# Row maxima and their shift columns one step earlier, with three operand buffers, in a Macaron attention kernel

## Chip, cores and metric

The kernel runs on one core of a Trainium2 chip. The metric is the device time of one execution in microseconds. A core has a matrix engine (PE), a vector engine (DVE), an activation engine (ACT), a general one (POOL) and SP, which here only issues DMAs; each runs its own instructions in order and they meet through semaphores.

## What is computed

The input x has 32 sequences of 256 tokens with 128 features. The block adds half of a mixture of experts, then attention, then half of the same mixture of experts again. Each token goes to 2 of 12 experts; eight of them are real (128 to 256 to 128), four only give the token back.

```
x = x + 0.5 * ffn(layernorm(x))
x = x + attn(layernorm(x))
x = x + 0.5 * ffn(layernorm(x))

attn: Q, K, V = 16 heads of 8 from x @ W.T + b
      scores = Q K^T / sqrt(8) + prior_lambda * gaussian_mask(256)
      out = softmax(scores) V;  return out @ Wo.T + bo
ffn:  top 2 of 12 experts by logits + expert_bias, weights by softmax
      h = silu(x w1), y = h w2, summed with the weights; zero experts give w * x
```

The mask is a sum of two Gaussians of the distance between query and key, so it is near zero far from the diagonal: a band.

## The kernel before

x lies on chip in 64 tiles of 128 tokens. The experts' part is cut into ten segments of 8 or 16 tiles: POOL scatters token rows into the order of the experts by indirect DMA (line 924), PE, ACT and DVE work on groups of 256 rows (`experts`), and POOL gathers the results back (line 938); `combine` (lines 1214 and 1216) adds them to x on DVE.

Attention is 32 batches of 256 tokens. One `turn` per batch b, written out for PE, ACT and DVE, has eight steps s = 0 to 7. The order of each engine is the order of the code; expert blocks stand between turns (b = 4, 7, 12, 18, 25, 29), and a table puts the combines into 18 of the regular turns, mostly one each in steps 4 to 7.

- A step makes two of the 16 score tiles of batch b, keys by queries (`score_half`, line 569; banks ST), and two of the 16 tiles of raw products of queries and keys (`raw_half`, line 561; a ring of three banks MX). 16 small products each add the band (line 594). ACT turns scores into probabilities (line 849), and PE multiplies those with v (`weighted`, line 623).
- From the raws DVE takes the row maxima, two operations a step (`maxima`, line 1327). After eight tiles, the half gp = 0 or 1 of a batch, `columns` makes a high and a low part of the negative maxima (lines 1337 and 1339), PE turns these columns (`turn_cols`, line 635), and `merge` (line 1347) adds the turned columns to the queries: q_in becomes q_op, which the scores read. So the softmax's shift is in the product already. Merge of half 1 stands in step 3 and lets the scores of step 4 begin; merge of half 0 of the next batch stands in step 7 and lets those of the next turn's step 0 begin.
- Before, raws of batch b + 1 run in steps 3 to 7 and in steps 0 to 2 of the next turn: step s = 3 has tiles 0 and 1.
- Batch b + 2 is prepared meanwhile: its tokens are turned in step 2 (line 544), projected to queries and keys in step 3 (lines 552 to 554), and v in step 1 of the turn ahead. SP keeps the projected rows in DRAM (`keep_rows`, two DMAs) and brings them back as operands (`operand_rows`, six DMAs of 64 KB: three for k_op, three for q_in), since the rows of a head have to lie on four partition groups. Two buffers of k_op and q_in take turns; `operand_rows(b)` waits until the scores of batch b - 2 are done (`st_done` 16 (b - 1)).
- At a turn's step 4 and 5, PE turns the outputs of batch b - 1, DVE divides them, and makes o_lo, the low part of the output (line 1373, step 6); with it PE makes the output projection (lines 707 to 710, step 6). Statistics for the norm of batch b + 3 are in step 5 on DVE (lines 1070 and 1076), and POOL goes on with them (lines 970 to 983).

The turn ahead of batch 0 (b = -1) has raws but no scores; the last one has scores but no raws for a next batch. The function `banks_left` makes an expert block wait until PE's banks are free of the turn before.

Of the kernel before, what the change touches and what calls it, by code (L numbers as in the profile page):

```python
# [14 lines left out]
BF16 = mybir.dt.bfloat16  # L15
# [5 lines left out]
P = 128  # L21
# [22 lines left out]
def build(nc, x, wq, bq, wk, bk, wv, bv, wo, bo, lam, gate, ebias, w1, w2, ident, tri, prior, out, reach):  # L44
# [23 lines left out]
    WE = 1024  # L68
    RX, RY = 6, 4
    reach += reach % 2  # L70
# [53 lines left out]
    with ExitStack() as ctx:  # L124
# [108 lines left out]
        kq_lo = sb("kq_lo", [P, 2, L], BF16)  # L233
        k_op = sb("k_op", [P, 2, G, L], BF16)
        q_in = sb("q_in", [P, 2, G, L], BF16)
        q_op = sb("q_op", [P, G, L], BF16)
# [37 lines left out]
        gathered = [sem(f"gathered{t}") for t in range(TS)]  # L274
        kq_in = [sem(f"kq_in{i}") for i in range(2)]
        kq_out = sem("kq_out")
# [16 lines left out]
        def _(sp):  # L293
# [68 lines left out]
            def keep_rows(b):  # L362

                sp.wait_ge(A["kq_hi_ready"], b + 1)
                sp.wait_ge(A["kq_ready"], b + 1)
                wait(sp, kq_in[(b - 1) % 2], 96 * ((b - 1) // 2 + 1))
                for part, rows in enumerate((kq_hi, kq_lo)):
                    sp.dma_start(kq_kept[:, 2 * part:2 * part + 2, :], rows[:]).then_inc(kq_out, 16)

            def operand_rows(b):  # L370

                sp.wait_ge(kq_out, 32 * (b + 1))
                wait(sp, A["st_done"], 16 * (b - 1))
                for dst, which, parts in ((k_op, 1, (0, 0, 1)), (q_in, 0, (0, 1, 0))):
                    for r in range(3):
                        sp.dma_start(
                            dst[r::4, b % 2, :, :],
                            kq_kept[:, 2 * parts[r] + which, :].rearrange("(g i) c -> i g c", g=G)).then_inc(kq_in[b % 2], 16)

# [35 lines left out]
        def _(pe):  # L415
# [103 lines left out]
            def banks_left(b):  # L519

                pe.wait_ge(A["exp_done"], 16 * b)
                pe.wait_ge(A["max_done"], 16 * b + 10 if b < NBATCH else 16 * b)
                pe.wait_ge(A["ot_ready"], 2 * b - 1)
                wait(pe, A["shift_ready"], 2 * b + 1 if b < NBATCH else 2 * b)
                wait(pe, A["x_added"], b - 1)
# [30 lines left out]

            def raw_half(rb, par, v, k):

                gp, qt, j = v // 8, v % 8 // 4, v % 4
                r, g = 32 * j, 2 * gp + k  # L560
                return pe.matmul(banks[:, MX[(16 * rb + v) % 3], bass.ts(k, L)],  # L561
                                 q_in[r:r + 32, par, g, bass.ts(qt, P)], k_op[r:r + 32, par, g, :],
                                 start=k == 0, stop=True, skip_group_check=True)

            def score_half(b, par, u, k):

                gp, kt, j = u // 8, u % 8 // 4, u % 4
                r, g = 32 * j, 2 * gp + k
                return pe.matmul(banks[:, ST[u % 2], bass.ts(k, L)], k_op[r:r + 32, par, g, bass.ts(kt, P)],  # L569
                                 q_op[r:r + 32, g, :], start=k == 0, stop=True, skip_group_check=True)  # L570

            def four_scores(b, par, u, rb, rpar, v):

                if rb is not None:
                    pe.wait_ge(kq_in[rpar], 96 * (rb // 2 + 1))
                if b is not None:
                    wait(pe, A["shift_ready"], 2 * b + u // 8 + 1)
                for k in range(2):
                    for i in range(2):
                        if b is not None:  # L580
                            if k == 0:
                                wait(pe, A["exp_done"], 16 * b + u + i - 1)
                            score_half(b, par, u + i, k)
                        if rb is not None:
                            if k == 0:
                                wait(pe, A["max_done"], 16 * rb + v + i - 2)
                            raw_half(rb, rpar, v + i, k)

# [50 lines left out]
            def turn(b, par, ahead=True, main=True, behind=True):  # L639

                nxt = 1 - par
                for s in range(8):
                    rb, rpar, v = (b, par, 2 * s + 10) if s < 3 else (b + 1, nxt, 2 * s - 6)
                    raws = main if s < 3 else ahead
                    four_scores(b if main else None, par, 2 * s, rb if raws else None, rpar, v)
                    if main:
# [18 lines left out]
                    if s == 2:  # L665
                        if main:
                            weighted(b, par, 0)
                        if b + 2 < NBATCH:
                            turn_tokens_of(b + 2)
                    if s == 3:  # L670
                        if main:
                            weighted(b, par, 1)
                            wait(pe, A["v_ready"], min(b + 2, NBATCH))
                            turn_cols(b, par, 1)
                        if b + 2 < NBATCH:
                            project(b + 2)
# [23 lines left out]
                    if s == 6:  # L700
                        if main:
                            weighted(b, par, 4)
                        if behind:
# [7 lines left out]
                            mm.then_inc(A["proj_done"], 1)  # L711
                    if s == 7:
                        if ahead:
                            wait(pe, A["o_ready2"], b)
                            wait(pe, A["v_ready"], b + 2)
                            wait(pe, A["shift_ready"], 2 * b + 2)
                            turn_cols(b + 1, nxt, 0)
                        if main:
                            weighted(b, par, 5)
# [343 lines left out]
        def _(dve):  # L1063
# [216 lines left out]
            def attention_constants():  # L1280
# [5 lines left out]
                dve.tensor_copy(k_op[:].rearrange("p b g c -> p (b g c)"),  # L1286
                                k_rows[:, 0:1].broadcast_to([P, 2 * G * L]))
                done(dve.tensor_reduce(thirds_f[:], ident_f[0:96, :].rearrange("p (j c) -> p c j", c=32), AX.X, ALU.add))
# [52 lines left out]
            def merge(b, par, gp):  # L1341

                wait(dve, A["cols_turned"], 2 * b + gp + 1)
                dve.wait_ge(kq_in[par], 96 * (b // 2 + 1))
                wait(dve, A["st_done"], 16 * b - 8 + 8 * gp)
                two = slice(2 * gp, 2 * gp + 2)
                dve.tensor_tensor(q_op[:, two, :].rearrange("p g c -> p (g c)"),
                                  banks[:, M[1], :].bitcast(BF16)[:, 0:2 * L],
                                  q_in[:, par, two, :].rearrange("p g c -> p (g c)"), ALU.add).then_inc(A["shift_ready"], 1)

# [13 lines left out]
            def turn(b, par, ahead=True, main=True, behind=True):  # L1364
                nxt = 1 - par
                q, t0, t1 = ADDS.get(b, (0, 0, 0))
                for s in range(8):
                    rb, v = (b, 2 * s + 10) if s < 3 else (b + 1, 2 * s - 6)
                    raws = main if s < 3 else ahead
                    if s == 6 and behind:  # L1370
# [9 lines left out]
                    if s == 7 and ahead:  # L1380
                        merge(b + 1, nxt, 0)
                    if s == 2 and main:
                        columns(b, 1)
# [18 lines left out]
                    if s == 5 and b + 3 < NBATCH:  # L1402
                        batch_stats(b + 3)
                    if s == 6 and ahead:
                        columns(b + 1, 0)
# [77 lines left out]
```

## Time and profile before

| | |
|---|---|
| median of 3 runs | 1339.35 us (1336.86 to 1341.14) |
| profiled execution, its own time | 1338.8 us |
| its span | 1337.0 us |
| mean granted PE clock | 0.885 of full speed |
| PE busy | 986.8 us, 74% |
| PE weight loads | 654.8 us, 49% |
| DVE busy | 908.4 us, 68% |
| ACT busy | 719.9 us, 54% |
| POOL busy | 620.5 us, 46% |
| SP's DMA queue (q1) | 27.7% of the 16 DMA engines |
| POOL's DMA queue (q0) | 9.0% |
| chain that ended last | PE 44%, DVE 25%, issue 15%, ACT 7% |

Busy time is the union of an engine's instructions. "Issue" in the chain is time in which an engine waited for nothing that the profile shows; matmuls of a group overlap in the records, so a row with x16 gives the start of the group's first one. In the chain, the row maxima of line 1327 and the bands of line 594 take 8% each, more than any other line.

### The profile page before, as it was taken

The numbers are of one execution on the slowest core, as the hardware profiler recorded it, in microseconds if no ns is written. First come the engines' busy times: TensorE is split into PE (matmuls) and PEld (weight loads), VectorE is DVE, ScalarE is ACT, GpSimd is POOL, SyncE is SP. The second block draws the span as 40 slices with busy tenths as digits, with TensorE's granted clock in tenths as the row PEclk, the third lists the DMA queues.
The fourth block names the chain that finished last, engine by engine and source line by source line (L and its number), as shares of the span: only waits on it lengthen the run. The fifth ranks groups of instructions, "written<-read, shape, count | busy, mean of one in ns | idle before, by whom it ended". The sixth has DMA issues, their size and how long they took to land.

```text
span 1337.0 us, 37493 instructions
## 1 busy us (share of the span) xinstructions
PE 986.8 (74%) x13558; PEld 654.8 (49%) x13558; DVE 908.4 (68%) x2405; ACT 719.9 (54%) x1486; POOL 620.5 (46%) x697
## 2 busy tenths in 40 slices
PE   1368587787688888888888778887888876875770
PEld 1347243475347544574444654444754465443550
DVE  4547767685657788856887758888867853664524
ACT  1256444466446755657555665555685555441650
POOL 2555255413545454344442545454445445553544
PEclk9978678899879999978999889999998988785886
DMA  8354445262136311452112532113531265140464
GB/s 250 75 122 102 116 137 171 65 124 72 46 67 142 89 52 60 89 127 73 49 52 65 130 93 60 48 55 79 134 88 53 60 150 124 50 92 18 111 145 113
DMA packets 248881, 125.30 MB, mean 94 GB/s; under 512 B 124384, under 2 KB 238925, under 8 KB 248448
## 3 DMA queue, kind: packets, MB, share of 16 engines
q1 hardware_dynamic: 232320, 94.01, 27.7%
q0 software_dynamic: 16384, 28.89, 9.0%
q8 instruction: 116, 1.90, 0.6%
q14 instruction: 61, 0.50, 0.1%
HBM read 36.25 MB, written 65.31 MB: 76 GB/s over the span
## 4 chain that ended last, share of the span: by engine, by line
PE 44%; DVE 25%; issue 15%; ACT 7%; another core or an unknown queue 5%; POOL 2%; DMA 1%; SPq 0%; DVEq 0%; POOLq 0%; ACTq 0%
DVE row_max L1327 8%; PE banks L594 8%; PE banks L623 6%; PE banks L569 4%; PE banks L474 3%; PE banks L472 3%; PE banks L490 3%; PE banks L487 3%; PE banks L489 2%; PE banks L431 2%; PE banks L473 2%; DVE h_lo L1223 2%; ACT probs L849 2%; ACT h_hi L778 2%
## 5 line engine op out<-in xcount | busy, mean ns | idle before, releaser
L849 ACT ACTIVATE probs<-banks 128x512 f32<-128x512 f32 x512 | 281.1, 596 | 270.8 <-PE banks L594 235.2
L1327 DVE TENSOR_REDUCE row_max<-banks 128x2 f32<-128x512 f32 x512 | 330.9, 686 | 126.5 <-PE banks L594 101.7
L938 POOL DMA_INDIRECT big<-yg,slots x256 | 254.3, 993 | 279.9 <-ACT y_rows L784 98.1
L924 POOL DMA_INDIRECT xg<-xs,slots x256 | 253.7, 991 | 264.4 <-PE banks L594 154.3
L1223 DVE TENSOR_TENSOR h_lo<-h_f,h_hi 128x512 bf16<-128x512 f32 x198 | 134.4, 688 | 163.5 <-ACT h_hi L778 127.3
L623 PE MATMUL banks<-probs,v_op 128*32 128x256 f32 x2048 | 208.1, 416 | 9.2 <-issue 3.4
L569 PE MATMUL banks<-q_op,k_op 32*128 32x256 bf16 x1024 | 135.7, 293 | 82.7 <-issue 55.1
L776 ACT ACTIVATE h_f<-banks 128x512 f32<-128x512 f32 x198 | 120.2, 607 | 134.2 <-PE banks L474 93.7
L594 PE MATMUL banks<-band_parts,thirds 96*32 96x296 bf16 (+2 forms) x4096 | 191.4, 296 | 1.3 <-issue 1.3
L487 PE MATMUL banks<-w_all,h_hi 128*128 x792 | 158.1, 229 | 42.8 <-DVE h_lo L1223 18.1
L490 PE MATMUL banks<-w_all,h_lo 128*128 x792 | 153.2, 228 | 3.6 <-issue 3.5
L489 PE MATMUL banks<-w_all,h_hi 128*128 x792 | 154.0, 229 | 1.1 <-issue 1.0
L472 PE MATMUL banks<-x_cols,w_all 128*128 128x256 bf16 x396 | 118.9, 300 | 48.1 <-issue 15.3
L561 PE MATMUL banks<-k_op,q_in 32*128 32x256 bf16 x1024 | 138.4, 297 | 11.9 <-DVE row_max L1327 8.5
L594 PEld LDWEIGHTS banks<-band_parts,thirds 96*32 96x32 bf16 x4096 | 104.2, 100 | 67.0 <-issue 66.7
L569 PEld LDWEIGHTS banks<-q_op,k_op 32*128 32x128 bf16 x1024 | 45.1, 93 | 161.7 <-issue 144.7
L778 ACT ACTIVATE h_hi<-banks 128x512 bf16<-128x512 f32 x198 | 120.3, 608 | 0.0
L473 PE MATMUL banks<-x_cols,w_all 128*128 128x256 bf16 x396 | 119.4, 301 | 0.0
L474 PE MATMUL banks<-x_cols,w_all 128*128 128x256 bf16 x396 | 118.9, 300 | 0.2 <-issue 0.2
L487 PEld LDWEIGHTS banks<-w_all,h_hi 128*128 128x128 bf16 x792 | 81.3, 103 | 62.7 <-issue 57.7
L784 ACT ACTIVATE y_rows<-banks 128x256 f32<-128x256 f32 x198 | 77.9, 398 | 58.7 <-PE banks L490 37.3
L623 PEld LDWEIGHTS banks<-probs,v_op 128*32 128x32 f32 x2048 | 87.4, 118 | 24.3 <-issue 18.2
(173 smaller groups left out, 1662.0 us busy)
## 6 DMA issues: line engine op xcount, KB each, us to landing
yg<-y_rows SPq DMA_DIRECT2D x198, 128.0 KB
k_op<-kq_kept SPq DMA_DIRECT2D x96, 64.0 KB
q_in<-kq_kept SPq DMA_DIRECT2D x96, 64.0 KB
xg<-zeros SPq DMA_DIRECT2D x2, 2944.0 KB
xg<-xs,slots POOLq DMA_INDIRECT x256
big<-yg,slots POOLq DMA_INDIRECT x256
kq_kept<-kq_hi SPq DMA_DIRECT2D x32, 128.0 KB
kq_kept<-kq_lo SPq DMA_DIRECT2D x32, 128.0 KB
```

Of the source, the lines that this page charges most:

```text
L472: pe.matmul(o, w_hi, hi, start=True, stop=False)
L487: pe.matmul(o, h_hi[:, n % 4, cols], w_hi, start=c == 0 and j == 0, stop=False, skip_group_check=True)
L489: pe.matmul(o, h_hi[:, n % 4, cols], w_lo, start=False, stop=False, skip_group_check=True)
L490: mm = pe.matmul(o, h_lo[:, n % 4, cols], w_hi, start=False, stop=c == 1, skip_group_check=True)
L569: return pe.matmul(banks[:, ST[u % 2], bass.ts(k, L)], k_op[r:r + 32, par, g, bass.ts(kt, P)], q_op[r:r + 32, g, :], start=k == 0, stop=Tr ...
L594: return pe.matmul(banks[32 * r:32 * r + 32, bank, :].rearrange("p (k c) -> p k c", k=2)[:, :, c0:c1], thirds[:], bc(band_parts[:, first:f ...
L623: mm = pe.matmul(banks[32 * j:32 * j + 32, PV, bass.ts(k, L)], v_op[:, par, kt, J * (2 * gp + k) + j, :], probs[:, w // 2 % 2, j, bass.ts( ...
L849: act.activation(probs[:, q % 2, u % 4, :], banks[:, ST[u % 2], :], ACT.Exp).then_inc(A["exp_done"], 1)
L924: pool.indirect_dma_start(xg[q], bass.IndirectOffsetOnAxis(slots[:, q % 4, c, t:t + 1], 0), xs[:, q % 2, t, :], None, bounds_check=groups[ ...
L938: pool.indirect_dma_start(y_back[:, i, c, :], None, yg[q], bass.IndirectOffsetOnAxis(slots[:, q % 4, c, t:t + 1], 0)).then_inc(gathered[i] ...
L1223: dve.tensor_tensor(h_lo[:, n % 4, :], h_f[:, n % 3, :], h_hi[:, n % 4, :], ALU.subtract).then_inc(C["lo_ready"], 1)
L1327: dve.tensor_reduce(row_max[:, gp, :, qt, j], banks[:, MX[(16 * b + v) % 3], :].rearrange("p (k c) -> p k c", k=2), AX.X, ALU.max).then_in ...
```

## The change

Raws of batch b + 1 begin in step 2 instead of 3 (tile 2s - 4 instead of 2s - 6), and those of the own batch end after step 1 (tile 2s + 12). The columns of half 1 go from step 2 to step 1, those of the next batch's half 0 from step 6 to step 5; their turning goes from the end of step 3 to step 2, ahead of the turning of tokens, and from step 7 to step 6, behind the output projection. The merges stay in steps 3 and 7, behind the maxima of those steps. k_op, q_in and the semaphores kq_in become three, and `operand_rows(b)` waits for the scores of one batch earlier.

```
-    RX, RY = 6, 4
+    RX, RY, KB = 6, 4, 3
-        k_op = sb("k_op", [P, 2, G, L], BF16)
-        q_in = sb("q_in", [P, 2, G, L], BF16)
+        k_op = sb("k_op", [P, KB, G, L], BF16)
+        q_in = sb("q_in", [P, KB, G, L], BF16)
-        kq_in = [sem(f"kq_in{i}") for i in range(2)]
+        kq_in = [sem(f"kq_in{i}") for i in range(KB)]
...
             def operand_rows(b):
                 sp.wait_ge(kq_out, 32 * (b + 1))
-                wait(sp, A["st_done"], 16 * (b - 1))
+                wait(sp, A["st_done"], 16 * (b - 2))
...
             def banks_left(b):
-                pe.wait_ge(A["max_done"], 16 * b + 10 if b < NBATCH else 16 * b)
+                pe.wait_ge(A["max_done"], 16 * b + 12 if b < NBATCH else 16 * b)
...
             def turn(b, par, ahead=True, main=True, behind=True):     # PE
-                    rb, rpar, v = (b, par, 2 * s + 10) if s < 3 else (b + 1, nxt, 2 * s - 6)
-                    raws = main if s < 3 else ahead
+                    rb, v = (b, 2 * s + 12) if s < 2 else (b + 1, 2 * s - 4)
+                    raws = main if s < 2 else ahead
...
                     if s == 2:
                         if main:
                             weighted(b, par, 0)
+                            wait(pe, A["v_ready"], min(b + 2, NBATCH))
+                            turn_cols(b, par, 1)
                         if b + 2 < NBATCH:
                             turn_tokens_of(b + 2)
                     if s == 3:
                         if main:
                             weighted(b, par, 1)
-                            wait(pe, A["v_ready"], min(b + 2, NBATCH))
-                            turn_cols(b, par, 1)
...
-                    if s == 7:
                         if ahead:
                             wait(pe, A["o_ready2"], b)
                             wait(pe, A["v_ready"], b + 2)
                             wait(pe, A["shift_ready"], 2 * b + 2)
                             turn_cols(b + 1, nxt, 0)
+                    if s == 7:
...
                 dve.tensor_copy(k_op[:].rearrange("p b g c -> p (b g c)"),
-                                k_rows[:, 0:1].broadcast_to([P, 2 * G * L]))
+                                k_rows[:, 0:1].broadcast_to([P, KB * G * L]))
...
             def turn(b, par, ahead=True, main=True, behind=True):     # DVE
-                    rb, v = (b, 2 * s + 10) if s < 3 else (b + 1, 2 * s - 6)
-                    raws = main if s < 3 else ahead
+                    rb, v = (b, 2 * s + 12) if s < 2 else (b + 1, 2 * s - 4)
+                    raws = main if s < 2 else ahead
-                    if s == 2 and main:
+                    if s == 1 and main:
                         columns(b, 1)
-                    if s == 6 and ahead:
+                    if s == 5 and ahead:
                         columns(b + 1, 0)
```

DVE in steps 5 to 7 of a regular turn with combines, before: statistics (1070, 1076), combine (1214, 1216), o_lo, the maxima of step 6, columns, combine, the maxima of step 7, merge.

```order
L1070 BN_STATS a_stats<-x_all 128x6 x2
L1076 BN_AGGR a_meanvar<-a_stats 128x2 x2
L1214 SCALAR_TENSOR_TENSOR x_all<-big,wts,x_all 128x128
L1216 SCALAR_TENSOR_TENSOR x_all<-big,wts,x_all 128x128
L1373 TENSOR_TENSOR o_lo<-banks,o_hi 128x256
L1327 TENSOR_REDUCE row_max<-banks 128x2 x2
L1337 TENSOR_SCALAR max_cols<-row_max 128x16
L1339 SCALAR_TENSOR_TENSOR max_cols<-row_max,max_cols 128x16
L1214 SCALAR_TENSOR_TENSOR x_all<-big,wts,x_all 128x128
L1216 SCALAR_TENSOR_TENSOR x_all<-big,wts,x_all 128x128
L1327 TENSOR_REDUCE row_max<-banks 128x2 x2
L1347 TENSOR_TENSOR q_op<-banks,q_in 128x512
```

The same place with the change:

```order
L1070 BN_STATS a_stats<-x_all 128x6 x2
L1076 BN_AGGR a_meanvar<-a_stats 128x2 x2
L1337 TENSOR_SCALAR max_cols<-row_max 128x16
L1339 SCALAR_TENSOR_TENSOR max_cols<-row_max,max_cols 128x16
L1214 SCALAR_TENSOR_TENSOR x_all<-big,wts,x_all 128x128
L1216 SCALAR_TENSOR_TENSOR x_all<-big,wts,x_all 128x128
L1373 TENSOR_TENSOR o_lo<-banks,o_hi 128x256
L1327 TENSOR_REDUCE row_max<-banks 128x2 x2
L1214 SCALAR_TENSOR_TENSOR x_all<-big,wts,x_all 128x128
L1216 SCALAR_TENSOR_TENSOR x_all<-big,wts,x_all 128x128
L1327 TENSOR_REDUCE row_max<-banks 128x2 x2
L1347 TENSOR_TENSOR q_op<-banks,q_in 128x512
```

The two operations of the columns now stand ahead of the first combine and of o_lo; between the maxima of step 6 and those of step 7 only the combine is left.

PE at the end of step 2 and of step 3, before: the last bands and `weighted` of step 2 with the tokens' turning, and, after the products of step 3, the columns' turning ahead of the projection.

```order
L623 MATMUL banks<-probs,v_op 32x256 x4
L544 MATMUL banks<-ident_f,a_xn 128x128 x2
...
L594 MATMUL banks<-band_parts,thirds 32x2x148 x2
L623 MATMUL banks<-probs,v_op 32x256 x4
L635 MATMUL banks<-ident_h,max_cols 128x128 x4
L552 MATMUL banks<-a_xt_hi,wq_hi 128x256
```

The end of step 2 with the change:

```order
L594 MATMUL banks<-band_parts,thirds 32x2x148 x2
L623 MATMUL banks<-probs,v_op 32x256 x4
L635 MATMUL banks<-ident_h,max_cols 128x128 x4
L544 MATMUL banks<-ident_f,a_xn 128x128 x2
L569 MATMUL banks<-q_op,k_op 128x256
```

The four turnings of columns have moved ahead of the whole of step 3. In the same way those of step 7 have moved behind the output projection of step 6, ahead of the products of step 7.

## Rows read from the trace of the kernel before

**Rows 1.** Busy time by window, turn 14: window, us, engines, PEclk, DMA share, GB/s

```profile
651.80:671.93 20.13, 16.69 (x296) 9.55 (x297) 17.69 (x43) 11.40 (x22) 10.01 (x12) 1.00 0.17 54
```

The engine columns are PE, PE's weight loads, DVE, ACT and POOL, with the number of instructions in brackets.

**Rows 2.** Timeline of DVE, steps 5 to 7 of turn 14: start us, us

```profile
666.80 0.32 DVE L1214 SCALAR_TENSOR_TENSOR x_all<-big,wts,x_all 128x128 f32<-128x128 f32 x1
...
669.08 0.36 DVE L1337 TENSOR_SCALAR max_cols<-row_max 128x16 bf16<-128x16 f32 x1
...
670.22 1.28 DVE L1327 TENSOR_REDUCE row_max<-banks 128x2 f32<-128x512 f32 x2
671.42 0.41 DVE L1347 TENSOR_TENSOR q_op<-banks,q_in 128x512 bf16<-128x512 bf16 x1
```

**Rows 3.** Source view of line 1347, the merge; ns, then idle us and times

```profile
L1347 DVE TENSOR_TENSOR q_op<-banks,q_in x64: 406/415/426, 163.7 to 1196.5; 128x512 bf16<-128x512 bf16 x64
...
  remote: 3.9, 3
  PE banks L635: 2.0, 3
```

**Rows 4.** Timeline of PE, turn 17, from its first scores to those of step 4

```profile
712.15 0.27 PE L569 MATMUL banks<-q_op,k_op 32*128 32x256 bf16 x1 [0.49 <-issue]
...
712.48 0.56 PE L594 MATMUL banks<-band_parts,thirds 96*32 96x180 bf16 x13
...
716.96 0.60 PE L594 MATMUL banks<-band_parts,thirds 96*32 96x296 bf16 x14
...
718.78 0.64 PE L594 MATMUL banks<-band_parts,thirds 96*32 96x296 bf16 x16
...
719.78 0.40 PE L635 MATMUL banks<-ident_h,max_cols 128*128 128x128 bf16 x4
...
720.02 0.27 PE L552 MATMUL banks<-a_xt_hi,wq_hi 128*128 128x256 bf16 x1
...
721.28 0.26 PE L569 MATMUL banks<-q_op,k_op 32*128 32x256 bf16 x1 [0.44 <-issue]
...
727.98 0.64 PE L594 MATMUL banks<-band_parts,thirds 96*32 96x296 bf16 x16
```

**Rows 5.** Timeline of DVE, turn 17, steps 0, 2, 3 and 7

```profile
713.80 1.29 DVE L1327 TENSOR_REDUCE row_max<-banks 128x2 f32<-128x512 f32 x2 [1.42 <-PE banks L594]
...
717.57 1.29 DVE L1327 TENSOR_REDUCE row_max<-banks 128x2 f32<-128x512 f32 x2 [0.23 <-PE banks L594]
718.89 0.20 DVE L1337 TENSOR_SCALAR max_cols<-row_max 128x16 bf16<-128x16 f32 x1
...
719.23 0.42 DVE L1354 TENSOR_TENSOR a_xt_lo<-banks,a_xt_hi 128x256 bf16<-128x256 f32 x1
719.57 1.28 DVE L1327 TENSOR_REDUCE row_max<-banks 128x2 f32<-128x512 f32 x2
...
729.14 1.28 DVE L1327 TENSOR_REDUCE row_max<-banks 128x2 f32<-128x512 f32 x2
```

**Rows 6.** Timeline of PE, turn 14: first scores of step 4, bands of step 7

```profile
660.89 0.26 PE L569 MATMUL banks<-q_op,k_op 32*128 32x256 bf16 x1 [0.73 <-issue]
...
668.82 0.64 PE L594 MATMUL banks<-band_parts,thirds 96*32 96x296 bf16 x16
```

**Rows 7.** Timeline of PE, the first raws of all and the first scores

```profile
150.91 0.61 PE L561 MATMUL banks<-k_op,q_in 32*128 32x256 bf16 x4 [0.65 <-DMA q_in<-kq_kept]
...
164.21 0.37 PE L569 MATMUL banks<-q_op,k_op 32*128 32x256 bf16 x1 [0.90 <-DVE q_op L1347]
```

**Rows 8.** Timeline of DVE, the setup of k_op

```profile
89.39 1.23 DVE L1286 CAST k_op<-k_rows 128x2048 bf16<-128x2048 f32 x1
```

**Rows 9.** SP's DMA issues at the start of turn 17

```profile
711.88 1.91 SPq L376 DMA_DIRECT2D q_in<-kq_kept  x3
```

**Rows 10.** Timeline of POOL, steps 5 and 6 of turn 14

```profile
667.36 0.73 POOL L973 TENSOR_TENSOR a_rstd<-a_var_eps,neg_half 128x2 f32<-128x2 f32 x1
668.76 0.61 POOL L983 TENSOR_TENSOR a_xn<-a_xn,a_rstd 128x256 f32<-128x256 f32 x1
```

## The prediction before the result

> **What bounds the kernel now.** I read the windows first, turn by turn. In turn 14, 20.13 us long at full clock, DVE works 17.69 us and PE 16.69 us [rows 1]: DVE is the fullest engine, but neither is full, so some chain links the two. The source view of the merge, line 1347, shows the link. The 64 merges make the query operand that the scores of steps 0 and 4 read. In turn 14 the merge at 671.42 lasts 0.41 and ends at 671.83 [rows 2]; the next turn's first score product starts at 671.93, the end of the window [rows 1], 0.10 later. DVE stood idle ahead of a merge only six times, 3.9 + 2.0 = 5.9 us in all [rows 3]; the other 58 follow the two maxima of their step without a gap. So a half turn closes like this: bands of step 3 or 7 on PE, two maxima on DVE (1.28 us), merge, scores. The part to follow is when those two maxima can start.
>
> In turn 17 the maxima of step 3 start at 719.57, right behind DVE's other work, though their bands had begun at 718.78 [rows 4, 5]. How soon can maxima follow their bands? In step 2 of that turn the bands begin at 716.96 and DVE, idle, starts at 717.57 [rows 4, 5]: 0.61 us. By that, step 3 could have started at 718.78 + 0.61 = 719.39, and it started at 719.57: PE and DVE are within 0.2 us of each other. Whatever leaves one of them uncovers the other.
>
> **The change, part by part.** The sum goes against the profiled execution, 1338.8 us (span 1337.0); the median of the three runs, 1339.35, lies 0.55 above it.
>
> *Merge of step 3, 29 regular turns.* The columns leave DVE's step 2 for step 1, and the turning of columns leaves the end of PE's step 3 for step 2. The turning costs PE 720.02 - 719.78 = 0.24 us [rows 4]. Before, it stood behind the raws of step 3; now it stands ahead of them: 718.78 + 0.24 + 0.61 = 719.63 against 719.57, +0.06 each, **+1.7 us**. The columns' time on DVE, 719.23 - 718.89 = 0.34 [rows 5], leaves the stretch but only re-enters one step earlier, where DVE was waiting for bands. Ends per turn: -0.18 (maxima back at 719.39) and +0.24 (all the turning).
>
> *Waits of merges for turned columns.* The columns are now turned a whole step ahead, so the 5.9 us should go. The largest part ends "remote" rather than at line 635, so some might be something else: **-5**, ends -5.9 and 0.
>
> *Merge of step 7, turns with combining (18).* The columns go from step 6 to step 5, ahead of o_lo, on which PE's output projection waits. So o_lo comes 0.34 later, the projection with it, and the turning now lies ahead of step 7: the bands at 668.82 become 669.40 and the maxima may start at 670.01. Before they started at 670.22 [rows 2, 6], held back by columns that took 0.36 us and the combine behind them. That gives -0.2 x 18 = **-3.6**. The other 13 turns have no combine: 727.98 + 0.34 + 0.24 + 0.61 = 729.17 against 729.14 [rows 4, 5], +0.03 each, **+0.4**.
>
> *Ends.* The turn ahead of the first batch gets one more pair of raws and maxima before its first scores. Five such pairs and a merge took 164.21 - 150.91 = 13.3 us, 2.66 each; a pair alone is 1.28 of DVE [rows 7, 5]. Taken halfway, **+1.9**. The last turn has one pair fewer at step 2, **-0.3**.
>
> *Memory.* The cast that clears k_op grows by half, 1.23 to about 1.85 [rows 8]; other setup runs beside it: **+0.3**, ends 0 and +0.6. The memset of q_in grows on POOL at the start, where DVE still waits for inputs: 0.
>
> *Transfers.* With three buffers, the six operand transfers are let go a turn's half earlier, from about the start of steps 0 and 1 to steps 5 to 7, in 24 turns. SP is in order: what stands behind these on its queue, next batch's stores and the expert loads, only moves earlier. What do they cost where they are? In turn 17 the three for q_in are issued at 711.88 to 713.79 [rows 9]; the bands of step 0 begin at 712.48, yet the maxima at 713.80 [rows 4, 5], 1.32 instead of 0.61: 0.71 late. But the half turn took 721.28 - 712.15 = 9.13 us [rows 4] against 660.89 - 651.80 = 9.09 in turn 14 [rows 1, 6], which has them ahead of its boundary. The delay was swallowed by slack: 0.04 us. I take **0** and keep 0.71 x 24 = 17 us to either side as the extreme ends.
>
> Sum: 1.7 - 5 - 3.6 + 0.4 + 1.9 - 0.3 + 0.3 = -4.6. From 1338.8 that is 1334.2, and 1334.8 on the median's footing: **1335 us**. What bounds the sum is that six of its terms are differences of tenths between two engines.
>
> **The rivals.**
>
> *B, the transfers were dear where they stood.* Leaving steps 0 to 3, where the trace shows the late maxima, frees more than 0.04: say half of 0.71 in each of 24 turns, -9, net 1326. For it: the late pair itself stands beside the issues. Against: turn 17's half with them is as short as turn 14's. The Trainium skill, "SBUF — State Buffer", section "Who interferes with whom", states that a DMA never contends with a compute engine; by that rule B is nothing. The trace's 0.71 [rows 4, 5, 9] speaks for some delay of signals beside the issues, whatever its cause.
>
> *C, the slower side: o_lo falls behind POOL.* In a turn with combining, step 5 runs statistics, combine at 666.80, o_lo; POOL's a_rstd runs at 667.36 for 0.73 [rows 2, 10]. With the columns' 0.34 ahead of it, the combine's first operation starts at 667.14 and ends at 667.46, so that it or the second one meets that stretch. A DVE operation beside POOL can stretch: the columns took 0.36 at 669.08 beside a POOL product of 0.61 that began at 668.76, and 0.20 when alone [rows 2, 5, 10]. If the combine waits until POOL ends at 668.09, o_lo comes some 0.65 later than I reckon, the maxima of step 7 at 670.66, 0.44 after 670.22. Times 18: +7.9, and the gain of -3.6 is lost: 1334.8 + 11.5 = 1346. It decides once o_lo comes over 0.2 us later than my 0.34. The same section of the Trainium skill states that a DVE instruction with two SBUF inputs contends with a GpSimd instruction that reads SBUF, and that the one that issued first keeps the port for its whole instruction. By that rule the wait is the whole 0.73; the stretched columns agree in kind, and no row shows a combine that started inside a_rstd.
>
> *D, the transfers strike where there is no slack.* In steps 6 and 7 everything is tight (0.03 us in turns without combining). If each of the 24 sets makes one of those maxima 0.71 late and half of it is kept, +8.5; with the terms above, 1343; if all is kept, 1352. I put it at 1345.
>
> *E, the change does not do what it says.* The six merges waited for something other than columns; they stay. Then -4.6 + 5: 1339.
>
> **How the numbers follow.** About 0.3%, 4 us, is what a measurement of this kernel can tell from no change. My forecast A has 0.38: a spread of some 4 us about 1335 sits across the bound of 1335.3, so half of it counts as faster. B has 0.27: the direct evidence is one late pair per turn and the half turn denies it. E has 0.07, C 0.13, D 0.15; C needs a POOL operation at just that tenth, D needs the slack to be missing on the mean. Faster 0.19 + 0.27 = 0.46; within 0.19 + 0.07 = 0.26; slower 0.28. The range runs from 1320, where B keeps three quarters of its 0.71 (1335 - 13, and a little for the early turns), to 1350 between D's middle and its end.
>
> **What would show it.** Right: no idle time ahead of line 1347; the turning directly ahead of the token turning in step 2 and behind the projection in step 6; columns at 0.20 and 0.23 us in step 5; o_lo some 0.34 behind; half turns as before to a tenth. B: first halves shorter by 0.3 or more in the turns whose transfers moved. C: combine operations of step 5 much over 0.32 us, o_lo late by more than 0.6. D: operand issues in steps 5 to 7 with maxima there far over 0.61 behind their bands. The forecast is wrong if the second halves of turns change by more than half a microsecond either way, or if the first halves of the expert turns move by whole microseconds.

## The result and the profile after

The changed kernel takes 1.0546 times the time of the kernel before (95% interval 1.0509 to 1.0584): 1412.41 us at the median against 1336.62. The ratio, 5.5% slower, is of the fast executions alone; the medians are of all ten. The forecast was 1335 us, with 1350 as its upper end. The profiled execution took 1401.1 us, 62 more than that of before; its mean granted clock is 0.839 where before had 0.885.

The first page of the profile after: engine sums, then two groups of products with their busy time, mean and the idle time ahead of them.

```profile
PE 1069.9 (76%) x13558; PEld 725.2 (52%) x13558; DVE 903.3 (65%) x2405; ACT 722.4 (52%) x1486; POOL 622.3 (44%) x697
...
L569 PE MATMUL banks<-q_op,k_op 32*128 32x256 bf16 x1024 | 165.7, 310 | 70.9 <-DVE q_op L1347 37.9
...
L561 PE MATMUL banks<-k_op,q_in 32*128 32x256 bf16 x1024 | 167.7, 312 | 14.7 <-DMA q_in<-kq_kept 6.8
```

With the same 13558 products PE is busy for 83 us more than before; DVE, ACT and POOL are within about 5. Score products (line 569) and raw products (line 561), which had 135.7 and 138.4 us, have 30 us more each. They did not change in number or size. The idle time ahead of the scores went down, from 82.7 to 70.9 us. So the loss is in products that keep PE for longer, not in a longer wait.

PE's timeline shows how, in step 0 of turn 17, at full clock (start us, us, and x2 where two instructions are in one row; in brackets the idle time ahead of it in us and what ended it):

```profile
740.64 0.29 PE L569 MATMUL banks<-q_op,k_op 32*128 32x256 bf16 x2 [1.24 <-DVE q_op L1347]
740.75 0.29 PE L561 MATMUL banks<-k_op,q_in 32*128 32x256 bf16 x2
740.86 0.29 PE L569 MATMUL banks<-q_op,k_op 32*128 32x256 bf16 x2
740.97 0.29 PE L561 MATMUL banks<-k_op,q_in 32*128 32x256 bf16 x2
741.19 0.64 PE L594 MATMUL banks<-band_parts,thirds 96*32 96x180 bf16 x16
```

Eight products of 32 rows each start in four waves 0.11 us apart, and the bands begin 0.55 us behind the first. Before, in the same place, they began 712.48 - 712.15 = 0.33 behind [rows 4]. The code says why. A product stands on rows 32 j of the array, with j the tile's number modulo 4. Scores have tile 2s. Raws had tile 2s - 6 or 2s + 10, two groups away; with the change they have 2s - 4 or 2s + 12, the same group. The score and the raw issued next to each other now want the same 32 rows.

The second thing to see is the clock. Two windows of the changed kernel, turn 14 and the first seven steps of turn 17 (us, PE, weight loads, DVE, ACT, POOL, clock, DMA):

```profile
669.80:694.90 25.10, 21.32 (x297) 12.65 (x298) 17.79 (x43) 11.37 (x22) 10.00 (x12) 0.80 0.14 43
740.64:757.20 16.56, 15.51 (x264) 9.60 (x264) 13.04 (x31) 10.18 (x20) 1.83 (x4) 1.00 0.17 45
```

Turn 14 took 20.13 us at clock 1.00 before [rows 1], and now 25.10 at 0.80, with the same DVE time; the seven steps of turn 17 ran at full clock. The start of turn 14:

```profile
669.80 0.29 PE L569 MATMUL banks<-q_op,k_op 32*128 32x256 bf16 x2 [2.06 <-DVE q_op L1347]
...
670.45 1.09 PE L594 MATMUL banks<-band_parts,thirds 96*32 96x180 bf16 x16
```

PE was idle for 2.06 us, and then the 16 bands take 1.09 us in place of 0.64: the lower of the two levels, 1.2 in place of 2.4 GHz.

### The profile page after: what moved, and what is told of

It is laid out like the page before. It is cut to its first block, busy times and chain, and to the rows that moved or that the text cites. A ratio compares the mean times of both kernels' runs of the same rounds, so it can differ in the third digit from the quotient of the medians.

```text
span 1399.3 us, 37493 instructions
## 1 busy us (share of the span) xinstructions
PE 1069.9 (76%) x13558; PEld 725.2 (52%) x13558; DVE 903.3 (65%) x2405; ACT 722.4 (52%) x1486; POOL 622.3 (44%) x697
## 4 chain that ended last, share of the span: by engine, by line
PE 53%; DVE 21%; issue 12%; ACT 5%; another core or an unknown queue 4%; DMA 2%; POOL 2%; SPq 1%; DVEq 0%; POOLq 0%; ACTq 0%
PE banks L594 12%; PE banks L623 7%; PE banks L569 6%; DVE row_max L1327 5%; PE banks L561 4%; DVE h_lo L1223 3%; PE banks L474 2%; PE banks L689 2%; ACT h_hi L778 2%; PE banks L472 2%; PE banks L431 2%; PE banks L487 2%; PE banks L490 2%; PE banks L473 2%
## 5 line engine op out<-in xcount | busy, mean ns | idle before, releaser
L569 PE MATMUL banks<-q_op,k_op 32*128 32x256 bf16 x1024 | 165.7, 310 | 70.9 <-DVE q_op L1347 37.9
L623 PE MATMUL banks<-probs,v_op 128*32 128x256 f32 x2048 | 211.1, 455 | 5.5 <-ACT ot_sb L842 2.1
L594 PE MATMUL banks<-band_parts,thirds 96*32 96x296 bf16 (+2 forms) x4096 | 201.0, 315 | 1.5 <-issue 1.5
L561 PE MATMUL banks<-k_op,q_in 32*128 32x256 bf16 x1024 | 167.7, 312 | 14.7 <-DMA q_in<-kq_kept 6.8
L594 PEld LDWEIGHTS banks<-band_parts,thirds 96*32 96x32 bf16 x4096 | 112.6, 104 | 74.3 <-issue 74.1
L569 PEld LDWEIGHTS banks<-q_op,k_op 32*128 32x128 bf16 x1024 | 62.6, 100 | 156.9 <-issue 142.6
L623 PEld LDWEIGHTS banks<-probs,v_op 128*32 128x32 f32 x2048 | 90.3, 129 | 12.9 <-issue 9.6
```

The source lines that it names most:

```text
L594: return pe.matmul(banks[32 * r:32 * r + 32, bank, :].rearrange("p (k c) -> p k c", k=2)[:, :, c0:c1], thirds[:], bc(band_parts[:, first:f ...
L623: mm = pe.matmul(banks[32 * j:32 * j + 32, PV, bass.ts(k, L)], v_op[:, par, kt, J * (2 * gp + k) + j, :], probs[:, w // 2 % 2, j, bass.ts( ...
```

## The experiments

Ratios are to the kernel before, timed beside it on the same chip. The table gives the mean length of 14 regular turns (8 to 10, 13 to 16, 19 to 23, 26, 27) in the profiled execution, from the first score product of a turn to that of the next, and how many of the 42 steps 0 to 2 in them had a mean granted clock over 0.97.

| kernel | ratio (95%) | turn, us | at full clock, of 42 |
|---|---|---|---|
| before | 1 | 20.27 | 32 |
| the change | 1.0546 (1.0509 to 1.0584) | 23.04 | 12 |
| e1, rows apart | 1.0015 (0.9973 to 1.0057) | 20.42 | 31 |
| e2, before with rows shared | 1.0344 (1.0265 to 1.0422) | 21.74 | 20 |
| e3, e1 with late transfers | 1.0037 (0.9993 to 1.0082) | 20.45 | 35 |
| e4, e1 without most transfers | 0.9942 (0.9904 to 0.9979) | 20.28 | 36 |
| e5, e1 with merges first | 0.9876 (0.9835 to 0.9916) | 19.88 | 37 |
| e6, e5 with rows shared | 1.0131 (1.0078 to 1.0184) | 20.70 | 32 |
| e7, e1 with half 0 as before | 0.9956 (0.9925 to 0.9988) | 19.99 | 34 |
| e8, e5 with columns behind o_lo | 0.9872 (0.9831 to 0.9914) | 19.57 | 32 |
| e9, rows shifted by one | 1.0454 (1.0390 to 1.0518) | 22.93 | 14 |
| e10, e7 with merge 1 first | 0.9896 (0.9859 to 0.9933) | 19.79 | 30 |
| e11, e8 with o_lo in step 5 | 0.9934 (0.9902 to 0.9967) | 20.44 | 17 |
| e12, e7 with rows shared | 1.0253 (1.0212 to 1.0294) | 21.44 | 32 |

**e1, the raws put on other rows.** Theory: shared rows. Rivals: transfers, or the clock by itself.

```
-                gp, qt, j = v // 8, v % 8 // 4, v % 4
+                gp, qt, j = v // 8, v % 8 // 4, (v + 2) % 4     # raw_half, maxima
```

> Edit: the change, with the four raw tiles of each quad taken in the order 2, 3, 0, 1, so that the raw of a step lies two row groups of 32 from the score beside it, as before the change. Theory (row groups): in the change raw tile 2s-4 and score tile 2s use the same 32 rows of the array, so products that ran four side by side run two at a time; each warm step is 0.16 to 0.22 us longer, some 8 x 31 x 0.2 = 50 us, and the rest is PE's clock. This run then shows steps 0, 1, 4, 5 at 1.42, 2.17, 2.41, 1.70 us again and a time of 1330 to 1360. Rival (transfers): the late signals beside the operand transfers in steps 6 and 7 make the loss; the time stays within 15 us of 1412. Rival (clock alone): longer idle stretches at the turn's end take PE to its lower level; the time stays over 1390.

The ratio went from 1.0546 to 1.0015: 0.0531 +- 0.0057, some 71 us, by one index. Step 1 of turn 15 in PE's timeline, second pair of tiles:

```profile
672.70 0.28 PE L569 MATMUL banks<-q_op,k_op 32*128 32x256 bf16 x1
672.70 0.28 PE L561 MATMUL banks<-k_op,q_in 32*128 32x256 bf16 x1
672.71 0.28 PE L569 MATMUL banks<-q_op,k_op 32*128 32x256 bf16 x1
672.71 0.28 PE L561 MATMUL banks<-k_op,q_in 32*128 32x256 bf16 x1
672.82 0.27 PE L569 MATMUL banks<-q_op,k_op 32*128 32x256 bf16 x1
```

Four products start within 0.01 us again. Steps 0, 1, 4 and 5 at full clock are back at 1.42, 2.17, 2.36 and 1.70 us, from 1.64, 2.38, 2.58 and 1.92 (step 1 in four of its eight; the other four took 2.37 to 2.56). What is left of the change moves the time by nothing that can be measured.

**e2, the same collision in the kernel before.** The same edit there puts raws on the scores' rows.

> Edit: the kernel before, with the raw tiles of each quad in the order 2, 3, 0, 1, which puts raw and score of a step on the same 32 rows; nothing else is changed. Theory (row groups): steps 0, 1, 4, 5 at about 1.64, 2.38, 2.57, 1.92 us, time 1375 to 1405. Rivals (transfers, clock alone): no change, 1330 to 1345.

As expected, 1.0344, 46 us, with steps 0, 1, 4 and 5 at 1.64, 2.38, 2.62 and 1.92 us. Sharing rows is enough to make a slower kernel, with nothing of the change's order in it. It costs less there than in the change, 0.034 against 0.053.

**e9, rows shifted by one.** Is it the same rows, or the same index of the tiles?

```
-                gp, qt, j = v // 8, v % 8 // 4, v % 4
+                gp, qt, j = v // 8, v % 8 // 4, (v + 1) % 4     # raw_half, maxima
```

> Edit: the change with the raw tiles of each quad in the order 1, 2, 3, 0, so that a step's four products stand on rows g, g+1, g+1, g+2 in the order in which they are issued. Theory (products on the same 32 rows wait for each other, in order): the second raw-score pair still shares rows, so most of the price stays: steps 4 and 5 at 2.45 to 2.57 and 1.80 to 1.92 us, time 1.02 to 1.055 of the kernel before. Rival (it is only the raw and the score of the same index that disturb each other, by what they read): as e1_rot, 0.995 to 1.005.

Most of the price stays, 1.0454. PE's timeline, step 2 of one turn:

```profile
655.93 0.28 PE L569 MATMUL banks<-q_op,k_op 32*128 32x256 bf16 x1
655.94 0.28 PE L561 MATMUL banks<-k_op,q_in 32*128 32x256 bf16 x2
656.05 0.27 PE L569 MATMUL banks<-q_op,k_op 32*128 32x256 bf16 x2
656.07 0.37 PE L561 MATMUL banks<-k_op,q_in 32*128 32x256 bf16 x2
656.27 0.27 PE L569 MATMUL banks<-q_op,k_op 32*128 32x256 bf16 x1
```

By the code the first score is on rows g, the first raw and the second score on g + 1, the second raw on g + 2. Both raws start beside the first score; the second score, on the first raw's rows, comes 0.11 later, and the second raw has passed it. So a clash does not hold up what stands behind it on other rows. The shared rows themselves are what takes long: four of the eight products are on them, and the last starts 656.27 - 655.93 = 0.34 us behind the first, as in the change, 740.97 - 740.64 = 0.33, where every group has four.

**e3 and e4, the transfers.** e3 puts their wait back; e4 leaves out all operand transfers but those of the first three batches, so that later batches compute on old rows.

```
-                wait(sp, A["st_done"], 16 * (b - 2))
+                wait(sp, A["st_done"], 16 * (b - 1))            # e3
...
+                if b >= KB:                                     # e4, operand_rows
+                    return
```

> Edit: as e1_rot, and the operand transfers wait for the scores of the batch before as in the kernel before (st_done 16 (b - 1)), so that they are issued at the start of a turn again and not in steps 5 to 7. If the moved transfers cost what they delay in steps 6 and 7 (0.7 us in about half of 24 turns, and idle time there that takes the clock of steps 0 to 2 with it), this is 8 to 40 us faster than e1_rot. If they cost nothing there, it is equal or, since the raws of step 2 may now wait for rows, up to 15 us slower.

> Edit: as e1_rot, but the six operand transfers are made for the first three batches alone; all later batches compute on the rows of these. It leaves out 29 x 6 transfers of 64 KB. If transfers delay signals wherever they stand, it is 15 to 50 us faster than e1_rot, and no band-to-maxima distance of a warm step is over 0.7 us. If they are hidden, it is within 6 us of e1_rot.

e3 differs from e1 by +0.0022 +- 0.0061: where the transfers stand makes no difference that shows. e4 is 0.0073 +- 0.0056 below e1, some 10 us (2 to 17), between the 6 expected of hidden transfers and the 15 of a strong effect: the 174 transfers of 64 KB that it leaves out cost about 0.06 us each. Both runs have the rows apart, so they say what transfers cost there; no run takes the change with its shared rows and moves the transfers back.

**e5 and e6, merges ahead of the maxima.**

```
+                    if s == 3 and main:
+                        merge(b, par, 1)
+                    if s == 7 and ahead:
+                        merge(b + 1, nxt, 0)
                     if raws:
                         maxima(rb, v)
                         maxima(rb, v + 1)
-                    if s == 3 and main:
-                        merge(b, par, 1)
-                    if s == 7 and ahead:
-                        merge(b + 1, nxt, 0)
```

> Edit: as e1_rot, and the merges of steps 3 and 7 stand ahead of the two maxima of their step on DVE; the columns are turned a whole step earlier now, so nothing holds them. In e1_rot the merge still follows the maxima, and PE is idle 1.2 to 1.6 us ahead of step 0 and 0.5 to 0.7 ahead of step 4 in the regular turns. Theory (the change bought nothing because the merges stayed behind the maxima): both idle stretches shrink by most of that, a regular turn goes from 20.4 to 18.8 to 19.6 us, DVE's 17.7 being the floor, and the time is 1285 to 1315. Rival: the raws wait for the ring of three banks, the idle time only moves to them; within 10 us of e1_rot's 1337.

> Edit: the change as it is (raw and score on the same rows), with the merges ahead of the maxima as in e5_rot_merge. The collision cost 75 us in the changed kernel (1412 against 1337) and 43 in the kernel before (1382 against 1338). Theory (about half of the 75 is PE's clock, which falls after the longer idle stretch that the change leaves at the end of a turn): without that stretch the collision costs 30 to 50 us here, e6 minus e5. Rival (the collision's price does not depend on the idle time): 65 to 85.

e5 is the first kernel that beats before, at 0.9876, but a turn fell to 19.88, not to 18.8 to 19.6: both theories had a part. The idle time ahead of steps 0 and 4 is gone (0.14 us or less in most turns); step 0 grew from 1.42 us to between 1.9 and 2.9 in most turns, as raws wait for the ring of three banks: PE's waits of line 561 for maxima went from 16.8 us in e1 to 45.6. One turn by windows:

```profile
645.37:665.07 19.70, 17.40 (x296) 9.54 (x297) 17.43 (x43) 11.10 (x23) 10.02 (x13) 1.00 0.18 55
```

PE and DVE have 17.4 us of work each in 19.70. In e6 sharing rows costs 0.0255 +- 0.0067, about half of what it costs in the change.

**e7 and e12, half 0 as before.** The columns of the next batch's half 0 go back to step 6 and their turning to step 7; e7 has the rows apart, e12 shares them.

```
-                    if s == 5 and ahead:
+                    if s == 6 and ahead:
                         columns(b + 1, 0)
...
-                            turn_cols(b + 1, nxt, 0)            # PE, step 6
+                            turn_cols(b + 1, nxt, 0)            # PE, step 7
```

> Edit: as e1_rot, but the columns of the next batch's half 0 are made in step 6 and turned in step 7 as in the kernel before; half 1 stays early. The prediction's term for half 0 was -3.2 us, so by it this is 3 us slower than e1_rot (1340). By e1_rot's rows, where steps 6 and 7 of turns with combining take 7.0 to 7.8 us against 6.93 before, it is 2 to 12 us faster (1325 to 1335): o_lo no longer waits behind the columns.

> Edit: the change as it is, raw and score on the same rows, but with the columns of half 0 made in step 6 and turned in step 7 as in the kernel before (as in e7, which has the rows apart and stands at 0.9956). It tells why sharing rows costs 0.053 of the time in the change, 0.034 in the kernel before and 0.026 with merges first. Theory (the surplus is PE's clock, lost in steps 0 to 2 after the longer idle stretch that turning half 0 early leaves at the end of a turn): with the turning back in step 7 that stretch is 1.1 or 0.5 us again, and the price falls to 0.03 to 0.038: 1.026 to 1.034 of the kernel before. Rival (the surplus comes with the early half 1 or the early transfers): the price stays at 0.048 or over, 1.044 or more.

e7 is at 0.9956, 0.0059 +- 0.0053 under e1: early half 0 costs about 8 us. e12 is at 1.0253, just under the 1.026 that its theory named: the price of sharing falls to 0.0297 +- 0.0052, 40 us. So the other 31 us (+- 10) of the change's 71 are there only when rows are shared and half 0 is turned early. What e12's PE does at the end of turn 13:

```profile
676.82 0.38 PE L635 MATMUL banks<-ident_h,max_cols 128*128 128x128 bf16 x4 [0.22 <-issue]
677.13 0.64 PE L623 MATMUL banks<-probs,v_op 128*32 128x256 f32 x8
678.91 0.29 PE L569 MATMUL banks<-q_op,k_op 32*128 32x256 bf16 x2 [1.14 <-issue]
```

and the turn that follows:

```profile
678.91:699.36 20.45, 17.70 (x296) 10.61 (x297) 17.82 (x43) 11.20 (x22) 10.02 (x12) 1.00 0.17 53
```

The turning splits the idle time in two, 0.22 and 1.14 us, and turn 14 keeps clock 1.00: 20.45 us with rows shared. In the change the same turn follows one idle stretch of 2.06 us and runs at 0.80, 25.10 us. Over the 14 turns, 32 of 42 early steps are at full clock in e12 and 12 in the change. The idle time in e12 is both split and shorter in sum, and it is no safeguard: turn 9 of e12 also follows 1.14 us, runs at 0.72 and takes 24.10 us, and e2, with 1.14 us ahead of most turns, has 20 of 42.

Turns that stay at full clock from end to end show what the shared rows cost by themselves. In seven such turns e12 takes 0.46 to 0.64 us more than e7 (turn 14: 20.45 against 19.97), and in the two that there are, turns 20 and 23, the change takes 0.40 and 0.45 more than e1. In turn 14 of e12 steps 0, 1, 4 and 5 lose 0.87 us, and steps 2, 3 and 6 give 0.38 of it back. At full clock, then, sharing costs some 0.5 us a turn, and no more in the change than in e12. Over 32 turns that would be 16 us; by this estimate the rest of both prices, 55 of 71 us and 24 of 40, comes in turns with steps at the lower clock; over the executions behind the ratios the mean granted clock goes from 0.880 to 0.835 between e1 and the change, and from 0.880 to 0.859 between e7 and e12.

**e8, e10 and e11, looking for a faster order.** All three start from the kernels above: e8 is e5 with the columns of half 0 behind o_lo in step 6; e10 is e7 with the merge of half 1 ahead of the maxima of step 3; e11 is e8 with o_lo and these columns in step 5 ahead of the statistics.

```
+                    if s == 6 and ahead:        # e8, behind o_lo; e11: both at s == 5
+                        columns(b + 1, 0)
...
+                    if s == 3 and main:         # e10, ahead of the maxima
+                        merge(b, par, 1)
```

> Edit: as e5_rot_merge, with the columns of half 0 right behind o_lo and ahead of the maxima of step 6, so that o_lo comes 0.34 us earlier; their turning stays behind the output projection. Theory (the columns ahead of o_lo lengthen PE's idle time in step 6 and take its clock there): 3 to 15 us faster than e5_rot_merge. Rival: the turning now waits for the columns instead, gain under 3 us or a loss.

> Edit: as e7_rot_half0_old (only half 1 early), with the merge of half 1 ahead of the maxima of step 3; half 0 and its merge as in the kernel before. e7 stands at 0.9956 of the kernel before with step 3 at 3.15 us; with the merge first step 3 was 2.40 in e5. Some of it comes back where the raws of step 4 wait for DVE. Expected 0.3 to 0.7 us a turn: 0.980 to 0.990. Rival (DVE is the bound of the turn already): 0.991 to 0.998.

> Edit: as e8_rot_merge_olo, with o_lo and the columns of half 0 in step 5 right behind its maxima, ahead of the statistics and the combine. In e8 PE is idle 0.98 us ahead of the output projection in turns with combining. Theory (what stands ahead of o_lo on DVE sets the end of step 6): that idle time falls under 0.3, and the time is 0.975 to 0.985 of the kernel before. Rival (DVE, 17.9 us busy of 19.6 in e8's turns, is the bound): 0.985 to 0.990, the idle time shows up ahead of another step.

e8 is level with e5 (0.9872 against 0.9876, +- 0.0058), which favours its rival; a gain of up to 8 us is not excluded. e10 came in at the upper end of what was expected, 0.9896, and its interval reaches into the rival's range. e11 missed both of its ranges: 0.9934, slower than e8 by 0.0062 +- 0.0053. The source views of e11, the output projection and the raws (ns; then idle us and times, PE and weight loads together):

```profile
L707 PE MATMUL banks<-wo_hi,o_hi x64: 219/229/314, 203.0 to 1212.8; 128*128 128x128 bf16 x64
its engine sat idle before it (us, times) until:
  issue: 9.4, 21
  DVE o_lo L1400: 6.4, 12
```

```profile
L561 PE MATMUL banks<-k_op,q_in x1024: 267/278/416, 148.2 to 1187.3; 32*128 32x256 bf16 x171
its engine sat idle before it (us, times) until:
  DVE row_max L1327: 103.7, 155
```

In e8 the projection waits 47.9 us for o_lo and the raws 43.2 us for maxima. In e11 the first falls to 6.4, and the second rises to 103.7. The wait was moved to the ring, and only 17 of the 42 steps are at full clock; that the second follows from the first is not shown.

## Why the prediction was wrong

**The step that failed is one that it does not have.** It prices turnings, columns, merges, transfers and setup, and for the raws only a change of place: "half turns as before to a tenth". Moving the raws by one step of two tiles moved them onto the scores' rows in every step. At full clock that costs 0.21 or 0.22 us in each of steps 0, 1, 4 and 5, some 0.5 us a turn after what other steps give back, and more where the clock falls. e1 takes back 71 us, e2 brings 46 into the kernel before. Both were to be seen ahead: the tile numbers in the code, and products that started together in the trace of before (the first four of turn 17 from 712.15 to 712.16). The Trainium skill, "TensorE: Matmul & The Clock Gate", section "Why this matters for your kernels", says that products with few rows run side by side when each one's operands lie at partitions of a row group of its own. The traces agree: starts 0.01 us apart in e1, 0.11 apart in the change.

**Rivals.** C forecast a slower kernel through POOL; its mechanism did not appear. In e1, turn 15, DVE's timeline has the combine's second operation (line 1216) begin inside POOL's a_rstd:

```profile
685.97 0.34 DVE L1214 SCALAR_TENSOR_TENSOR x_all<-big,wts,x_all 128x128 f32<-128x128 f32 x1
686.35 0.35 DVE L1216 SCALAR_TENSOR_TENSOR x_all<-big,wts,x_all 128x128 f32<-128x128 f32 x1
686.62 0.42 DVE L1373 TENSOR_TENSOR o_lo<-banks,o_hi 128x256 bf16<-128x256 f32 x1
```

```profile
686.22 0.72 POOL L973 TENSOR_TENSOR a_rstd<-a_var_eps,neg_half 128x2 f32<-128x2 f32 x1
```

It took 0.35 us, as the trace of before has for the like. The rule that was cited from the Trainium skill's page "SBUF — State Buffer", section "Who interferes with whom", would have made it wait for the end of a_rstd, 686.94; here it did not, nor in any of the 16 such starts of e1, each of 0.35 us. Inside POOL's larger product of line 983 (128x256) one combine did take 0.58 us.

What D looked for is there. In turn 13 of the change PE's and DVE's timelines have the bands of step 7 and the maxima behind them:

```profile
666.66 0.64 PE L594 MATMUL banks<-band_parts,thirds 96*32 96x296 bf16 x16
...
667.96 1.41 DVE L1327 TENSOR_REDUCE row_max<-banks 128x2 f32<-128x512 f32 x2 [0.84 <-PE banks L594]
```

That is 1.30 us in place of 0.61, with DVE idle, behind operand transfers issued from 661.37 on. It is so, 1.30 to 1.43, in eight of the 14 turns, all with a combine between the maxima of steps 6 and 7. The five turns without one have the same transfers there and 0.59, so transfers alone do not make the delay; what does is open. After the eight turns PE is idle for 2.05 to 2.13 us, after the five for 1.24: the 2.06 us ahead of turn 14 contain the delay. With rows apart it is rare: 1.50 and 1.63 in turns 13 and 20 of e1, and one turn of e3. There e3 bounds the price of the place: moving the transfers back is worth between 0.4% less and 0.8% more time, which holds the forecast's 0, excludes the 0.6% that D's middle comes to, and has B's 0.7% only near its edge. In the change itself that price was not measured.

**The terms that were there**, read from e1, where the rows do not disturb them:

- *Merge of step 7* was forecast at -3.2 us in all; e1 against e7 shows +8 (0.8 to 15). The delay of o_lo was sized rightly: it starts 686.62 - 685.50 = 1.12 us behind the last statistics' start, against 667.43 - 666.64 = 0.79 before, 0.33 later. The maxima came later all the same: in turns 13 to 15, 20, 21 and 27 steps 6 and 7 took 7.68 to 7.84 us together, in e7 6.92 to 7.19. Two things were missing. One is the clock. PE's timeline of e1, end of turn 15:

```profile
687.10 0.29 PE L707 MATMUL banks<-wo_hi,o_hi 128*128 128x128 bf16 x1 [1.31 <-DVE o_lo L1373]
...
687.92 0.63 PE L635 MATMUL banks<-ident_h,max_cols 128*128 128x128 bf16 x4
...
689.03 1.09 PE L594 MATMUL banks<-band_parts,thirds 96*32 96x296 bf16 x16
```

  After 1.31 us of idle time PE runs at its lower level: the turning takes 0.63 in place of 0.38 in e12, the bands 1.09. It is so, behind 1.31 to 1.37 us, in turns 14, 15, 21 and 27. Turns 13 and 20 have the same 1.31 us and keep the upper level; what they have is the late maxima, in turn 20:

```profile
849.92 0.64 PE L594 MATMUL banks<-band_parts,thirds 96*32 96x296 bf16 x16
...
851.55 1.45 DVE L1327 TENSOR_REDUCE row_max<-banks 128x2 f32<-128x512 f32 x2 [0.95 <-PE banks L594]
```

  How the 8 us divide between the two, no run shows.
- *Waits of merges*: forecast -5, measured -3.2; one wait of 2.7 us is left in e1 of the 5.9 [rows 3].
- *Half 1 and these waits together* were forecast at -3.3, and with the ends and the cast at -1.4; e7, which has all of these and not half 0, is 0.0044 (0.0012 to 0.0075) under before, 6 us. The direction held.
- *Start*: in the changed kernel from the first raw to the first score 164.95 - 149.88 = 15.07 us against 13.30 [rows 7], +1.8 for the forecast +1.9; e1 has the same 15.07. The cast of k_op took 1.76 us for the 1.85 reckoned:

```profile
L1286 DVE CAST k_op<-k_rows x1: 1760/1760/1760, 89.0 to 89.0; 128x3072 bf16<-128x3072 f32 x1
```

With the rows apart the change is worth nothing that can be measured (1.0015); the forecast of 1335, 0.9968, lies just under that interval. The chain that the prediction described was right in one respect, and e5 shows it: the merge behind the maxima holds a half turn back, and the change left it there; e5, which moves it ahead, is 0.0139 +- 0.0058 under e1.

That the 31 us of surplus come with the lower clock rests on the turns at full clock, where there is no surplus, on e12 against the change and on the counts of steps. e6 ties it to the idle stretch ahead of step 0: it turns half 0 early and has the late maxima too (1.30 to 1.45 us), but with the merges first PE is idle there for 0.03 us or less in most turns, and sharing costs 0.0255. What makes that stretch long in the change, the early half 0 by itself or the late maxima with it, is not shown: e12 takes away both, as its maxima of step 7 stand right behind DVE's other work (1.23 us behind their bands, no idle time). Why the chip lowers the clock after one idle stretch and not after another is not settled by these runs either. Turn 20 of the change keeps full clock behind 2.09 us of idle time, and turn 9 of e12 loses it behind 1.14.

## What to carry to other kernels

When small products are packed side by side, a change of order is also a change of which rows stand beside which: write down the row group of each product in issue order, before and after, ahead of any reckoning with waits. Making an input ready earlier buys little while its consumer stays where it was in its engine's order (0.4% in e7); move the consumer (another 1.4% from e1 to e5), and then look for the next full engine. And an idle stretch of PE is to be priced with the clock of what follows it: with rows shared, turn 14 took 20.45 us at clock 1.00 and 25.10 at 0.80. Whether it helps more to split such a stretch or to shorten it, these runs do not tell apart.

## What the runs showed of the hardware

- Two products of 32 rows on the same row group start 0.11 us apart at full clock where products on four groups start within 0.01; a product on another group starts meanwhile, even one that stands later in the code (e9). One shared group among three is nearly as dear as two among two: 1.0454 (e9) against 1.0546, as the fullest group sets the time.
- At full clock sharing rows costs 0.40 to 0.64 us a turn (e12 against e7, the change against e1); most of its price comes with the lower clock.
- The price of the same collision went from 0.026 (e6) over 0.030 (e12) and 0.034 (e2) to 0.053 (the change); the idle stretches of PE and the clock of the steps behind them differ.
- DVE's maxima began some 0.7 us late behind PE's bands in eight of 14 turns of the change, beside operand transfers and only in turns with a combine; in sum, with rows apart, 174 transfers cost 10 us (2 to 17).
